# Local attention: the turned queries copied by ScalarE, squares halved in two parts, inverse norms behind the exponentials

## The diff under test

Four things move. The copy of the turned queries (qT) goes from VectorE's list to ScalarE's, right behind the copy of the turned keys. GpSimd halves the squares of queries and of keys in separate instructions (256 and 128 columns each), those of the queries ahead of its addition for the keys. ScalarE computes the inverse norms of t+2 behind both groups of exponentials and behind the copy of the weighed values (oT), where they stood between the two groups. VectorE rotates the queries of t+2 ahead of the sum of the squares. The split of `rotate_half` into `straight` and `crossed` moves one wait (ka_ready) behind the straight product and changes no arithmetic.

```diff
-                def halve_squares(t):
-                    pool.wait_ge(sq2_ready, t + (START + 1))
-                    v = sq2[:, :].rearrange("p (g d) -> p g d", d=DH)
+                def halve_squares(t, j):
+                    if j:
+                        pool.wait_ge(sq2_ready, t + (START + 1))
+                    else:
+                        pool.wait_ge(sqq_ready, t + (START + 1))
+                    v = sq2[:, j * INNER:(j + 1) * INNER].rearrange("p (g d) -> p g d", d=DH)
                     for i, n in enumerate((DH // 2, DH // 4)):
                         if i:
-                            pool.wait_ge(half_ready, 2 * t + (START + 1))
+                            pool.wait_ge(half_ready, 4 * t + (START + 2 * j + 1))
                         nc.gpsimd.tensor_tensor(...)
...
                 def attend(t, u, off, left):          # GpSimd
                     if left >= 2:
+                        halve_squares(t + 2, 0)
                         add_k(t + 2, u)
-                        halve_squares(t + 2)
+                        halve_squares(t + 2, 1)
...
+                def copy_qT(t):                        # ScalarE
+                    act.wait_ge(qT_ps, t + (START + 1))
+                    A.copy(qT[:, :, :], bank(3).rearrange("p (a b) -> p a b", a=H // 2)).then_inc(qT_ready, 1)
...
                     if left >= 1:
                         copy_kT(t + 1, 1 - u)
+                        copy_qT(t + 1)
                     if left >= 2:
                         squares_k(t + 2)
                     if left >= 1:
                         shifted_v(t + 1, off + TILE)
                         exps(t + 1, 0)
+                        exps(t + 1, 1)
+                    copy_oT(t)
                     if left >= 2:
                         inv_norms(t + 2)
-                    if left >= 1:
-                        exps(t + 1, 1)
-                    copy_oT(t)
...
-                def rotate_k(t, u, nt, b=4):           # VectorE
+                def straight_k(t, u, nt, b=4):
                     dve.wait_ge(k2_ps, t + (START + 1))
                     dve.wait_ge(qkT_ps, t + (START - 1))
+                    straight(1, u, nt, b)
+
+                def crossed_k(t, nt, b=4):
                     dve.wait_ge(ka_ready, t + START)
-                    rotate_half(1, u, nt, b).then_inc(rotk0_ready, 1)
+                    crossed(1, nt, b).then_inc(rotk0_ready, 1)
...
                 def sum_squares(t):
-                    dve.wait_ge(half_ready, 2 * t + (START + 2))
+                    dve.wait_ge(half_ready, 4 * t + (START + 4))
...
-                def copy_qT(t):
-                    dve.wait_ge(qT_ps, t + (START + 1))
-                    V.tensor_copy(qT[:, :, :], bank(3).rearrange("p (a b) -> p a b", a=H // 2)).then_inc(qT_ready, 1)
...
                     if left >= 2:
-                        rotate_k(t + 2, u, t + (2 - base))
-                    if left >= 1:
-                        copy_qT(t + 1)
+                        straight_k(t + 2, u, t + (2 - base))
+                    if left >= 2:
+                        crossed_k(t + 2, t + (2 - base))
                     copy_pT(t)
                     if left >= 1:
                         maxima(t + 1, 0)
                         maxima(t + 1, 1)
                     if left >= 2:
+                        rotate_q(t + 2, u, t + (2 - base))
                         sum_squares(t + 2)
                         guard_squares(t + 2)
-                        rotate_q(t + 2, u, t + (2 - base))
```

More of the change, by code:

```diff
@@ L539, in _ @@
                 base = NT * l
+                halve_squares(base, 0)
                 add_k(base, 0)
-                halve_squares(base)
+                halve_squares(base, 1)
                 scale_k(base, 0)
                 keep_window(base, 0)
+                halve_squares(base + 1, 0)
                 add_k(base + 1, 1)
-                halve_squares(base + 1)
+                halve_squares(base + 1, 1)
                 scale_k(base + 1, 1)
@@ L880, in _ @@
                     mid_squares(4, 3)
+                    copy_qT(base)
                     mid_inv_std(4, 3)
@@ L1760, in _, with straight @@
                 hd = DH // 2
-                def rotate_half(j, u, nt, b):
+                def straight(j, u, nt, b):
                     q4 = PS[:, b * CH:(b + 2) * CH].rearrange("p (j h d) -> p j h d", j=2, h=H)
@@ L1765, in rotate_half, with crossed @@
                     V.tensor_tensor(a4[u][:, j], q4[:, j], tab[:, 0, j:j + 1, :].to_broadcast([P, H, DH]), ALU.mult)
+                def crossed(j, nt, b):
+                    q4 = PS[:, b * CH:(b + 2) * CH].rearrange("p (j h d) -> p j h d", j=2, h=H)
+                    tab = rotL[:, bass.ds(nt, 1), :].rearrange("p a (s j d) -> p (a s) j d", s=2, j=2)
                     V.tensor_tensor(b4[:, j, :, 0:hd], q4[:, j, :, hd:DH],
@@ L1779, in rotate_q @@
                     dve.wait_ge(qT_ps, t + (START - 1))
-                    rotate_half(0, u, nt, b).then_inc(rotq0_ready, 1)
+                    straight(0, u, nt, b)
+                    crossed(0, nt, b).then_inc(rotq0_ready, 1)
                 def add_parts(t, u):
@@ L1829, in _ @@
                 if l == 0:
-                    rotate_k(base, 0, 0)
+                    straight_k(base, 0, 0)
+                    crossed_k(base, 0)
                     mid_normed(4, 1)
@@ L1845, in _ @@
                     band_residual(3)
-                    rotate_k(base + 1, 1, 1)
-                    copy_qT(base)
+                    straight_k(base + 1, 1, 1)
+                    crossed_k(base + 1, 1)
                     mid_normed(4, 3)
                 else:
-                    copy_qT(base)
-                    rotate_k(base + 1, 1, 1)
+                    straight_k(base + 1, 1, 1)
+                    crossed_k(base + 1, 1)
                 maxima(base, 0)
@@ L1921, in _ @@
                         dve.wait_ge(rot_ready, START + l + 2)
-                        rotate_k(base + NT, 0, 0, 2)
+                        straight_k(base + NT, 0, 0, 2)
+                        crossed_k(base + NT, 0, 2)
                     if l < LAYERS - 1 and i == 9:
```

## The computation

```
def _layer(x, wqkv, qs, ksc, wo, lg, lb, w1, b1, w2, b2):
    h = shift_token(x)
    q, k, v = jnp.split(h @ wqkv, 3, axis=-1)
    q, k, v = (to_heads(q), to_heads(k), to_heads(v))
    q = l2norm(q) * qs              # t / clip(norm(t), 1e-12)
    k = l2norm(k) * ksc
    q, k = rotary_xpos(q, k)        # q*cos*scale + rotate_half(q)*sin*scale; k with 1/scale
    o = local_attention(q, k, v)    # softmax over this window and the one before
    x = x + o @ wo
    h = layer_norm(shift_token(x)) * lg + lb
    a, g = jnp.split(h @ w1 + b1, 2, axis=-1)
    return x + (a * gelu(g)) @ w2 + b2
for l in range(DEPTH):              # DEPTH = 2
    x = _layer(x, ...)
```

## Baseline

| what | value |
|---|---|
| time, median of three | 911.35 us |
| profiled execution, its own time / its span | 911.37 us / 909.6 us |
| PE busy over the span | 743.8 us (82%) |
| DVE busy | 697.5 us (77%) |
| ACT busy | 541.8 us (60%) |
| POOL busy | 487.5 us (54%) |
| DVE copies qT<-PS (L1803) | 32, median 682 ns |

### Its profile

One profiled execution on the slowest core, in us unless ns is written; L12 is line 12 of the kernel. 1 busy time (PEld: TensorE's weight loads), 2 busy tenths in 40 slices (PEclk: granted clock), 3 DMA queues, 4 the chain that ended last, 5 costly groups with the idle time before them and its releaser, 6 DMA issues.

```text
span 909.6 us, 17709 instructions
## 1 busy us (share of the span) xinstructions
PE 743.8 (82%) x5270; PEld 465.3 (51%) x5270; DVE 697.5 (77%) x2635; ACT 541.8 (60%) x1408; POOL 487.5 (54%) x375
## 2 busy tenths in 40 slices
PE   6767877877777887778987888888988888888887
PEld 4533445555455554545754556555533555555633
DVE  0848899999999999995456888888336888888433
ACT  3666455555555555455446787787635777777642
POOL 4001677777777777777613656656033666666100
PEclk9677899999999999999988999999999999999999
DMA  9500000000000000000000000000000000000001
GB/s 279 162 0 0 1 1 1 0 0 0 0 0 0 0 0 0 0 1 1 1 1 0 2 0 0 0 0 1 1 0 1 3 0 0 0 0 1 1 1 46
DMA packets 17691, 11.57 MB, mean 13 GB/s; under 512 B 6082, under 2 KB 16748, under 8 KB 17516
## 3 DMA queue, kind: packets, MB, share of 16 engines
q1 hardware_dynamic: 15932, 11.02, 3.9%
q10 hardware_dynamic: 1712, 0.01, 0.1%
HBM read 9.98 MB, written 1.05 MB: 12 GB/s over the span
## 4 chain that ended last, share of the span: by engine, by line
PE 33%; DVE 31%; issue 14%; ACT 10%; POOL 8%; DVEq 1%; ACTq 1%; DMA 1%; POOLq 0%
PE PS L972 28%; DVE arena L1651 13%; POOL arena L508 6%; ACT arena L699 4%; PE PS L976 3%; DVE arena L1766 2%; DVE arena L1768 2%; DVE arena L1821 2%; DVE cand L1633 2%; POOL arena L499 2%; DVE arena L1784 2%; DVE arena L1765 1%; ACT PS L826 1%; DVE ss L1792 1%; DVE PS L1637 1%
## 5 line engine op out<-in xcount | busy, mean ns | idle before, releaser
L699 ACT COPY arena<-PS 128x512 f32<-128x512 f32 x256 | 131.7, 600 | 134.7 <-PE PS L972 134.7
L442 POOL TENSOR_TENSOR arena<-arena 128x1024 f32<-128x1024 f32 x64 | 150.8, 2356 | 109.3 <-DVE arena L1651 109.3
L972 PE MATMUL PS<-ZA,ZB 64*128 64x512 f32 x512 | 130.9, 626 | 74.9 <-DVE arena L1651 54.7
L1651 DVE SCALAR_TENSOR_TENSOR arena<-PS,thr,arena 128x1024 f32<-128x1024 f32 x128 | 158.5, 1280 | 22.1 <-ACT arena L699 19.4
L826 ACT ACTIVATE PS<-PS,nmx 128x128 f32<-128x128 f32 x256 | 85.3, 334 | 43.8 <-DVE nmx L1807 43.8
L972 PEld LDWEIGHTS PS<-ZA,ZB 64*128 64x128 f32 x512 | 50.4, 189 | 115.9 <-issue 115.9
L972 PE MATMUL PS<-wqkv_s,hc 128*128 128x512 f32 (+1 forms) x130 | 68.3, 612 | 18.4 <-DVE arena L1768 18.4
L442 POOL TENSOR_TENSOR rotL<-arena 128x1024 f32<-128x1024 f32 x32 | 75.5, 2358 | 2.8
L499 POOL TENSOR_TENSOR arena<-arena 128x512 f32<-128x512 f32 x32 | 40.6, 1270 | 62.3 <-DVE arena L1768 62.3
L508 POOL TENSOR_TENSOR arena<-arena 128x512 f32<-128x512 f32 x64 | 63.7, 996 | 7.9 <-ACT arena L802 5.4
L976 PEld LDWEIGHTS PS<-ident,rotL 128*128 128x128 f32 x512 | 60.7, 192 | 9.5 <-issue 6.6
(11 more groups left out here) (220 smaller groups left out, 1800.2 us busy)
## 6 DMA issues: line engine op xcount, KB each, us to landing
rot_s<-in_rotary SPq DMA_DIRECT2D x1, 2048.0 KB
wqkv_s<-in_L_ffn_wqkv SPq DMA_DIRECT2D x1, 1536.0 KB
x_tok<-in_L_attn_x SPq DMA_DIRECT2D x4, 256.0 KB, 4.0
rotL<-in_L_ffn_wq SPq DMA_DIRECT2D x1, 1024.0 KB, 8.8
out<-x_tok SPq DMA_DIRECT2D x4, 256.0 KB, 2.3
wmod_s<-in_L_wmod SPq DMA_DIRECT2D x2, 384.0 KB, 6.2
w_s<-in_L_ffn_w SPq DMA_DIRECT2D x1, 682.0 KB
arena<-in_L_ffn_expert_down SPq DMA_DIRECT2D x1, 512.0 KB, 10.6
```

What stands on the lines that cost most here:

```text
L442: nc.gpsimd.tensor_tensor(out, a, b, ALU.add).then_inc(added_ready, 1)
L699: A.copy(head_s[2 * p + j][:, n * CH:(n + 1) * CH], bank(2 * j + n)).then_inc(pair_ready, 1)
L972: return nc.tensor.matmul(o, w, m, start=start, stop=stop)
L1651: V.scalar_tensor_tensor(out=head_s[h], in0=PS[:, 2 * j * CH:2 * (j + 1) * CH], scalar=thr[:, u, h:h + 1], in1=head_s[h], op0=ALU.is_ge, o ...
```

## Measured

Change in run time: -2.9%.

The changed kernel takes 884.92 us (median of four, 882.27 to 887.59) against 911.27 us before (907.75 to 915.09): ratio 0.971, 95% interval 0.9661 to 0.9759. The profiled execution took 887.59 us with a span of 885.8 us, 23.8 us less than the span before.

A forecast was written before the change was run, and what follows sets the result against it. The prediction took VectorE's list to bound the 9.7 us tile. With VectorE's loop at 8.85 us and ScalarE's at 8.9 to 9.1, about 0.7 us over 28 to 30 tiles gave 20 us: 892 us, range 886 to 902.

The forecast's parts named there:

- VectorE's list sets the tile, and the 0.6 us of the copy come off it: Changed stretches, both layers: VectorE's work bounds the 9.7 us tile; moving the query copy to ScalarE takes 0.6 us off.
- The wait of 0.25 us for GpSimd goes as well: VectorE before the sum of squares: its 0.25 us wait vanishes, through the earlier query rotation and partly earlier halving.
- ScalarE's key copy is followed by 0.53 us of idle time, so the query copy fits almost for free: ScalarE, 567.77 to 568.31 us: a 0.59 us query copy fits, ending near 568.4 instead of 568.87 us.
- ScalarE's loop comes to 8.9 to 9.1 us: ScalarE per tile: copies 1.1, copy end to first exponential 2.0, first exponential to key copy 5.8 to 6.0 us.
- About 0.7 us per tile, 20 us in all: Saving over some 28 to 30 full tiles, with both loops at about 9.0 us against 9.7 us before.
- Slack takes the later inverse norms: Inverse norms and scaled keys come about 1.1 us later; slack before TensorE turns the keys was expected to absorb it.
- The danger named for the other side: Late norms put scaled keys, their turning and scores in series on the path: 0.2 us more per tile, 917 us.

## Review

### Why the direction was right and the range missed

The main cause of the measured gain, 26 us, is that a ring through GpSimd no longer sets the tile. A ring is a chain of waits that comes back to the same instruction one tile later, so that its length is the time of a tile. Before, the rotated keys, GpSimd's addition for the keys and its two halvings (2.07 us), the sum of squares, and the rest of VectorE's list down to the next rotated keys made such a ring: 9.69 us by the chain of waits, and about 10.0 us at every second tile. With the rotation of the queries ahead of the sum, VectorE works 1.3 us before it needs GpSimd's result; with the query copy also gone from VectorE, the next ring is the one of maxima, exponentials, projection, turns and scores, 8.99 us. The gain needs three of the four parts, as each run without one of them shows against 884.9 us for the whole change (the kernel before took 908.5 to 911.3 us beside these runs): with the rotation of the queries put back behind the sum the kernel took 911.1 us (there another list of GpSimd, behind the late inverse norms, holds up the sum), with the query copy back on VectorE and undivided squares 905.0 us, with the inverse norms put back between the exponentials 915.5 us. The fourth part, the divided squares, is worth nothing in the whole change: without it the kernel took 886.6 us (882.7 to 888.0). The copy's move alone took 912.1 us.

"VectorE's list sets the tile, and the 0.6 us of the copy come off it": wrong as a mechanism, and the step that failed first. With the copy's move alone the tile stayed at 9.69 and 9.97 us, and the wait before the sum of squares grew from 0.25 to 0.85 us. VectorE idled only 0.94 us per tile, and that was read as proof that its list is the limit. But one of its two waits, the one for GpSimd, was the closing point of a ring that the copy is not in. The Trainium skill, Perfetto Trace Analysis, section "Identifying Performance Opportunities", advises to optimize the most contended engine first. In the windows of the changed stretch VectorE is the busiest of VectorE, ScalarE and GpSimd (34.4 of 39 us), and taking work off it alone did not make the kernel faster (ratio 1.0036). The advice of the Trainium skill, Perfetto Trace Analysis, section "Optimization Strategy", to find the gaps on that engine and what they wait for, is what leads to the halving.

"The wait of 0.25 us for GpSimd goes as well": right in fact, mis-sized in worth. It was taken as one small term beside the copy. It was the one that had to go first: the two moved orders (late inverse norms, rotation ahead of the sum) alone give 3.5 us, the copy alone costs 3.5 us, and copy and orders together, with undivided squares, give 22 us (886.57 against 908.53 us). That the orders alone give so little has a second reason that the forecast did not have: with them VectorE's scaling of the queries ran beside GpSimd's scaling of the keys and took 1.11 us for 0.69 us. It does so in the changed kernel too (median 1.02 us), where VectorE's list no longer sets the tile.

"ScalarE's key copy is followed by 0.53 us of idle time, so the query copy fits almost for free": right. It took 587 ns by its median and ended at 562.66 us, while TensorE was busy with the masks until 562.89 us.

"ScalarE's loop comes to 8.9 to 9.1 us": the number was met (8.99 us), the path only in part. From the copy of the weighed values on, the chain goes through TensorE (projection 1.16 us, turns 0.44 + 1.19 + 0.44 us, masks and scores about 1.5 us), not through ScalarE's copies.

"About 0.7 us per tile, 20 us in all": this is the term of the sum that was mis-sized. The 9.7 us were the distance of one pair of maxima, 560.47 to 570.16 us. The distance before alternates between 9.69 and about 10.0 us, with means of 9.85 and 9.89 us in the two layers, so a tile gave 0.86 and 0.90 us. The 26 distances inside the layers gave 22.9 us and the layers' ends 1.2 us, 24.1 us in all. That is most of the 7 us between forecast and result: with 24.1 us taken off 911.35 us the forecast would have been 887 us, inside the range. What is left is that the medians differ by 26.4 us and the traced spans by 23.8 us; executions of each kernel spread by 5 to 7 us, which covers it.

"Slack takes the later inverse norms": right by a hair. Counted from the start of the maxima, the scaling of the keys starts 1.9 us later than before (4.74 us for 2.85 us), where the forecast had the norms 1.1 us later. The scaled keys are ready at 569.76 us (568.72 + 1.04), and TensorE comes to turn them at 569.81 us. The danger named for the other side, that late norms put scaled keys on the path, was real for the variants: without the rotation's move the late norms and GpSimd's list behind them hold up every second tile by 1.8 us, and with undivided squares as well the kernel took 931.8 us.

What stays open is why the distance before alternates. In the chain of the kernel before, the longer distance has VectorE's register instructions (556.91 to 557.22 us) between the residual and the rotation of the keys. The timeline puts that gap of 0.20 us down to TensorE's turns; but the rotation starts 0.72 us after the start of the turns there and 0.43 us after it at the next tile, which speaks against the turns. That VectorE's list is on the ring is not enough for two periods either: with the two orders alone, and with late norms and copy alone, it is on the ring too, and every tile takes the same time (9.68 and 10.77 us). No run isolates the register instructions.

### What to carry to other kernels

In a pipeline over several engines, look for rings: follow the chain of waits from an instruction until it comes to the same instruction one tile later, and cut or shorten only what stands on that ring. A busy engine's list is the limit only if the ring runs through that list alone; if it passes through another engine, work taken off the busy one turns into waiting, and moves that give little or cost time one by one (the orders gave 3.5 us, the copy cost 3.5 us) can be worth 22 us together. After a reordering, look at the durations too, since it can bring instructions of two engines over each other. Read a tile's period over several tiles before multiplying it: here a loop over pairs of tiles had two periods.

### What the runs showed of the hardware

With the query copy on ScalarE and the inverse norms late, but the sum first and the squares undivided, a VectorE addition with both inputs in SBUF took 1.39 us where it started 0.2 us behind a GpSimd product, and 0.68 us in the kernel before, where it met none; it ended 0.55 us behind GpSimd's end (556.35 against 555.80 us), nearly as if it had stood still until then. In the changed kernel VectorE's scaling of the queries, also with both inputs in SBUF, started 0.5 us behind the same product, took 1.09 us for 0.69 us, and again ended 0.55 us behind it (570.31 against 569.76 us). The Trainium skill, SBUF — State Buffer, section "SBUF: two separate sides", calls the pair of ports that the two engines share an exclusive lock, held for a whole instruction, also by a VectorE instruction with two SBUF inputs against a GpSimd instruction that reads SBUF; by that rule, the trace agrees. So an order of instructions has a price beyond its waits: the later inverse norms brought GpSimd's scaling of the keys under VectorE's addition or its scaling of the queries. In the variant with the sum first and undivided squares, this and a slower scaling of the queries beside GpSimd's copy of the values cost 1.08 us per tile.

Within the two stretches TensorE's granted clock fell in the last tile of a layer and nowhere inside the steady stretches (1.00, which is 2.4 GHz, from 510 to 622 us in the kernel before), and in which layer it fell differs between the two traces. In the kernel before, 2.50 us of idle time before 633.82 us, in the first layer, left it at 1.00. In the changed kernel it went lower there:

```profile
620.00:624.00 4.00, 1.85 (x13) 1.56 (x14) 3.90 (x10) 2.98 (x15) 1.86 (x4) 0.93 0.00 2
624.00:628.00 4.00, 4.00 (x43) 3.33 (x45) 1.12 (x3) 2.17 (x5) 1.70 (x3) 0.64 0.02 4
```

The eight turns of scaled queries and keys there took 1.94 us for 1.11 us, and the last distance of the layer 10.43 us, where it was 9.10 us before. In the second layer it is the other way round: the kernel before has a granted clock of 0.57 from 844 to 848 us and a last distance of 10.69 us, the changed kernel 1.00 and 8.98 us. So the last tile gives back 1.3 us of the gain in the first layer and adds 1.7 us in the second, which is most of why the first stretch gained 10.4 us and the second 13.7 us. With one trace of each kernel, it is not shown how often each layer's end falls to the lower clock.
